# Transposes of an expert stage moved from the tensor engine to DMA, with the down product two tiles behind the gate

## What was changed

The rows are loaded by a transposing DMA straight from `xrow_dram` into `xgT` (128 x 512 f16), and their target and weight (8 bytes a row) by a plain DMA into `xm`. ScalarE and VectorE write `h` row by row as f16 halves into `hr`: the high half, 704 columns, and behind it the low half, with the last 64 columns of the low half first, so that the 1,408 columns are eleven whole blocks of 128. Two transposing DMAs a tile bring `hr` into `hT`, five blocks when the high half is there, six when the low half is. The block that holds both remainders (64 rows of high, 64 of low) meets the last 64 rows of the down weights, which stand twice in their block, so it takes two matmuls instead of three and the down product 17 instead of 18. TensorE has no transposes left in this stage; it does `gate_up` of tile i and then `down` of tile i - 2. The order of the loop changes from groups of four and eight tiles to six tiles, a loop of eight, and a rest. All transposing DMAs are issued by SP, in this order for step i: rows of tile i, target and weight of tile i, high block and low block of tile i - 2. `hr` and `hT` have two buffers, `xgT` four.

```diff
-        xg = view(4 * ROW // 2).rearrange("p (b w) -> p b w", b=4)
-        xgh = xg.bitcast(F16)
-        xgT = view(512, F16).rearrange("p (b n) -> p b n", b=2)
-        sg = view(2 * 768).rearrange("p (b n) -> p b n", b=2)
-        h32 = view(2 * 768).rearrange("p (b n) -> p b n", b=2)
-        hh = view(768, F16).rearrange("p (b n) -> p b n", b=2)
-        hl = view(768, F16).rearrange("p (b n) -> p b n", b=2)
+        xgT = view(1024, F16).rearrange("p (b q t) -> p b q t", b=4, q=4)
+        xm = view(8 * 2).rearrange("p (b w) -> p b w", b=8)
+        sg = view(2 * FF).rearrange("p (b n) -> p b n", b=2)
+        hr = view(2 * FF, F16).rearrange("p (b n) -> p b n", b=2)
+        hT = view(2 * FF, F16).rearrange("p (b c t) -> p b c t", b=2, c=HB)
...
+        def tile_of(u, j, lag):
+
+            i = u * 8 + j
+            return i, not isinstance(i, int) or 0 <= i - lag < NS
+
+        def nth(u, j, lag, of):
+
+            return u * (8 // of) + ((j - lag) // of + 1)
...
-            def load(t, j):
-                if isinstance(t, int) and 4 * t + j >= NS:
-                    return
-                if pos(t * 16):
-                    eng.wait_ge(s_y_out[j], t * 16)
-                eng.dma_start(xg[:, j, :], xrow_dram[ds(t * (4 * P) + j * P, P), :]).then_inc(s_xg_in[j], 16)
+            def load(u, j):
+
+                i, live = tile_of(u, j, 0)
+                if not live:
+                    return
+                if pos(i - 3):
+                    eng.wait_ge(s_gup, i - 3)
+                rows = ds(i * P, P)
+                eng.sem_inc(s_transpose_turn, 1)
+                eng.dma_start_transpose(xgT[:, j % 4, :, :], xrow_dram[rows, 0:256].bitcast(F16)).then_inc(s_xgT_in[j % 4], 16)
+                if pos(i - 7):
+                    eng.wait_ge(s_y_out[j % 4], 16 * nth(u, j, 8, 4))
+                eng.dma_start(xm[:, j % 8, :], xrow_dram[rows, 256:258]).then_inc(s_xm_in[j % 8], 16)
+
+            def transpose_h(u, j):
+
+                i, live = tile_of(u, j, 2)
+                if not live:
+                    return
+                eng.wait_ge(s_hhi, i - 1)
+                if pos(i - 3):
+                    eng.wait_ge(s_yp, i - 3)
+                eng.sem_inc(s_transpose_turn, 1)
+                eng.dma_start_transpose(hT[:, j % 2, 0:FC, :], hr[:, j % 2, 0:FC * P]).then_inc(s_hT_in[j % 2], 16)
+                eng.wait_ge(s_hlo, i - 1)
+                eng.sem_inc(s_transpose_turn, 1)
+                eng.dma_start_transpose(hT[:, j % 2, FC:HB, :], hr[:, j % 2, FC * P:HB * P]).then_inc(s_hT_in[j % 2], 16)
+
+            def tile(u, j):
+                if j >= 4:
+                    load(u, j)
+                transpose_h(u, j)
...
+            def scatter(u, j):
+                i, live = tile_of(u, j, 2)
+                if not live:
+                    return
+                eng.wait_ge(s_yev, i - 1)
                 eng.sem_inc(s_scatter_turn, 1)
-                q = (j + 3) % 4
-                eng.indirect_dma_start(y_dram, bass.IndirectOffsetOnAxis(ap=xg[:, q, 256:257].bitcast(U32), axis=0),
-                                       yy[:, q, :], None).then_inc(s_y_out[q], 16)
+                eng.indirect_dma_start(y_dram, bass.IndirectOffsetOnAxis(ap=xm[:, (j - 2) % 8, 0:1].bitcast(U32), axis=0),
+                                       yy[:, (j - 2) % 4, :], None).then_inc(s_y_out[(j - 2) % 4], 16)
...
-                for q in range(4):
-                    l = nc.tensor.transpose(PSH[6][:, q * P:q * P + P], xgh[:, j, q * P:q * P + P], ident16[:, :])
-                l.then_inc(s_xgTp, 1)
...
+            def gate_up(u, j):
+
+                i, live = tile_of(u, j, 0)
+                if not live:
+                    return
+                e = expert(j)
+                eng.wait_ge(s_xgT_in[j % 4], 16 * nth(u, j, 0, 4))
+                if pos(i - 1):
+                    eng.wait_ge(s_hmul, i - 1)
+                for c in range(EB):
                     cols = slice(c * 512, min(c * 512 + 512, GUW))
                     for k in range(DK):
                         w = [GU[:, ds(e, 1), k, h, cols].rearrange("p a n -> p (a n)") for h in range(2)]
-                        xs = [xgT[:, par, (k * 2 + h) * P:(k * 2 + h + 1) * P] for h in range(2)]
-                        l = three(GUP[:, par, cols], xs[0], xs[1], w[0], w[1], k == 0, k == DK - 1)
-                    return l
-
-                if not isinstance(i, int) or i < NS:
-                    eng.wait_ge(s_xgT_ready, i + 1)
-                    if pos(i - 1):
-                        eng.wait_ge(s_hhi, i - 1)
-                        eng.wait_ge(s_hlo, i - 1)
-                    gate_up(0)
-                if not isinstance(i, int) or i >= 1:
-
-                    if pos(i):
-                        eng.wait_ge(s_hmul, i)
-                    for c in range(FB):
-                        l = nc.tensor.transpose(GUP[:, last, c * P:c * P + P], h32[:, last, H0[c]:H0[c] + P], ident32[:, :])
-                    l.then_inc(s_hTp, 1)
-                if not isinstance(i, int) or i < NS:
-                    gate_up(1)
-                    gate_up(2).then_inc(s_gup, 1)
-                    if not isinstance(i, int) or i + 1 < NS:
-                        xt(t, j + 1)
-                if not isinstance(i, int) or i >= 1:
-
-                    if pos(i):
-                        eng.wait_ge(s_hhi, i)
-                        eng.wait_ge(s_hlo, i)
-                    if pos(i - 1):
-                        eng.wait_ge(s_yev, i - 1)
-                    if isinstance(i, int) and i == 1:
-                        eng.wait_ge(s_so_ready, B)
-                        eng.wait_ge(s_wd_pool, 1)
-                    eng.wait_ge(s_wdlo, e1 + 1)
-                    for c in range(FB):
-                        w = [WD[:, ds(e1, 1), h, c, :].rearrange("p a n -> p (a n)") for h in range(2)]
-                        l = three(PS[:, 7, 0:D], hh[:, last, c * P:c * P + P], hl[:, last, c * P:c * P + P], w[0], w[1], c == 0, c == FB - 1)
-                    l.then_inc(s_yp, 1)
+                        xs = [xgT[:, j % 4, k * 2 + h, :] for h in range(2)]
+                        l = three(GUP[:, j % 2, cols], xs[0], xs[1], w[0], w[1], k == 0, k == DK - 1)
+                l.then_inc(s_gup, 1)
+
+            def down(u, j):
+
+                i, live = tile_of(u, j, 2)
+                if not live:
+                    return
+                e, par = expert(j - 2), j % 2
+                eng.wait_ge(s_hT_in[par], 32 * nth(u, j, 2, 2))
+                if pos(i - 3):
+                    eng.wait_ge(s_yev, i - 3)
+                if isinstance(i, int) and i == 2:
+                    eng.wait_ge(s_so_ready, B)
+                    eng.wait_ge(s_wd_pool, 1)
+                eng.wait_ge(s_wdlo, e + 1)
+                o = YP[:, par, :]
+                w = [[WD[:, ds(e, 1), h, c, :].rearrange("p a n -> p (a n)") for h in range(2)] for c in range(FB)]
+                for c in range(FC):
+                    three(o, hT[:, par, c, :], hT[:, par, FC + 1 + c, :], w[c][0], w[c][1], c == 0, False)
+                nc.tensor.matmul(o, hT[:, par, FC, :], w[FC][0], start=False, stop=False)
+                nc.tensor.matmul(o, hT[:, par, FC, :], w[FC][1], start=False, stop=True).then_inc(s_yp, 1)
+
+            def tile(u, j):
+                gate_up(u, j)
+                down(u, j)
...
-                    for c in range(FB):
-                        l = nc.tensor.transpose(GUP[:, last, c * P:c * P + P], h32[:, last, H0[c]:H0[c] + P], ident32[:, :])
-                    l.then_inc(s_hTp, 1)
...
-            def tile(t, j):
-                i, par, last = t * 4 + j, j % 2, (j + 1) % 2
-                if not isinstance(i, int) or i >= 1:
-
-                    if pos(i):
-                        eng.wait_ge(s_hTp, i)
-                    if pos(i - 2):
-                        eng.wait_ge(s_yp, i - 2)
-                    act(hh[:, last, :], GUP[:, last, 0:768], ACT.Copy).then_inc(s_hhi, 1)
-                if not isinstance(i, int) or i < NS:
+            def tile(u, j):
+                i, live = tile_of(u, j, 0)
+                if live:
                     eng.wait_ge(s_gup, i + 1)
+                    act(sg[:, j % 2, :], GUP[:, j % 2, 0:FF], ACT.Silu, scale=1.0 / ES).then_inc(s_silu, 1)
+                    eng.wait_ge(s_hmul, i + 1)
                     if pos(i - 1):
-                        eng.wait_ge(s_hmul, i - 1)
-                    act(sg[:, par, 0:FF], GUP[:, par, 0:FF], ACT.Silu, scale=1.0 / ES).then_inc(s_silu, 1)
+                        eng.wait_ge(s_hT_in[j % 2], 32 * nth(u, j, 2, 2))
+                    act(hr[:, j % 2, 0:FF], sg[:, j % 2, :], ACT.Copy).then_inc(s_hhi, 1)
...
-            def xev(i, j):
-                eng.wait_ge(s_xgTp, i + 1)
-                if pos(i - 1):
-                    eng.wait_ge(s_gup, i - 1)
-                v.tensor_copy(xgT[:, j % 2, :], PSH[6][:, 0:512]).then_inc(s_xgT_ready, 1)
...
```

(125 more changed lines are left out.)

## The program it belongs to

```python
def _L0_ffn_ref(hidden_states, gate_w, w_in_gate, w_in_up, w_out, bias):
    ...
    for e in range(N_EXPERTS):
        g = jnp.einsum('td,fd->tf', x, w_in_gate[e])
        u = jnp.einsum('td,fd->tf', x, w_in_up[e])
        h = jax.nn.silu(g) * u
        y = jnp.einsum('tf,df->td', h, w_out[e])
        out = out + routes[:, e, None] * y
    out = out + bias
    return out.reshape(B, S, D)
x = L0_attn_hidden_states
xn = _layernorm(x, axis=-1)
s = _L0_attn_ref(xn, ...)
g = _silu(_L0_ffn_ref(xn, ...))
x = x + s * g
```

## Baseline

| | |
|---|---|
| median of 3 runs | 861.63 us (861.57 to 863.67) |
| the profiled execution: its own time, its span | 863.13 us, 861.4 us |
| busy over the span: TensorE, VectorE, ScalarE, GpSimd | 736.9, 600.7, 467.8, 365.0 us |
| 630 to 820 us (30 or so tiles), 190 us: TensorE, VectorE, ScalarE, GpSimd busy | 186.97, 79.96, 45.60, 27.92 us |
| the same stretch: granted clock of TensorE, busy share of the 16 DMA engines, rate | 1.00, 0.13, 40 GB/s |

### Profiler output for the unedited kernel

The page is one execution under the profiler, slowest core; times in us unless marked ns, Lnnn a source line. Parts: engine busy times, 40 slices in busy tenths (PEclk is TensorE's granted clock), DMA queues, the critical chain, the costliest instruction groups (busy, mean ns, idle before and its releaser), DMA issues. The chain is left out here.

```text
span 861.4 us, 20044 instructions
## 1 busy us (share of the span) xinstructions
PE 736.9 (86%) x6338; PEld 591.1 (69%) x6339; DVE 600.7 (70%) x1381; ACT 467.8 (54%) x1376; POOL 365.0 (42%) x420
## 2 busy tenths in 40 slices
PE   0637898999999999999999998579999999999930
PEld 0525687888888888888888887446666667666620
DVE  6897778888888888888888888565344444434426
ACT  2824676777787777777777777452222222222211
POOL 3765776444444545444444577711111111111115
PEclk9987999999999999999999999879999999999985
DMA  9511231101110100111011111542111111111165
GB/s 316 209 35 44 75 126 58 36 13 46 46 33 12 46 33 16 42 46 34 12 46 46 35 48 34 209 165 93 41 44 39 37 43 43 37 38 46 33 216 193
DMA packets 25447, 59.46 MB, mean 69 GB/s; under 512 B 3585, under 2 KB 12929, under 8 KB 25153
## 3 DMA queue, kind: packets, MB, share of 16 engines
q1 hardware_dynamic: 20656, 47.63, 16.2%
q0 software_dynamic: 3744, 10.27, 3.3%
q10 hardware_dynamic: 1008, 1.07, 0.5%
HBM read 42.66 MB, written 16.29 MB: 68 GB/s over the span
## 5 line engine op out<-in xcount | busy, mean ns | idle before, releaser
L661 PE MATMUL PS<-W,WK 128*128 128x256 f16 (+1 forms) x618 | 169.9, 275 | 2.7 <-DVE WK L1471 2.1
L662 PE MATMUL PS<-W,WK 128*128 128x256 f16 (+1 forms) x618 | 169.7, 275 | 0.0
L663 PE MATMUL PS<-W,WK 128*128 128x256 f16 (+1 forms) x618 | 169.6, 274 | 0.0
L645 POOL DMA_INDIRECT y_dram<-WK x39 | 37.5, 961 | 229.8 <-DVE WK L1492 225.8
L661 PE MATMUL PS<-WK 128*128 128x256 f16 (+1 forms) x448 | 116.8, 261 | 16.9 <-ACT WK L1011 13.2
L603 POOL TENSOR_TENSOR rm<-ms,half_c 128x2 f32<-128x2 f32 x64 | 45.4, 709 | 191.5 <-DVE ms L1398 191.3
L663 PE MATMUL PS<-WK 128*128 128x256 f16 (+1 forms) x448 | 117.0, 261 | 0.0
L662 PE MATMUL PS<-WK 128*128 128x256 f16 (+1 forms) x448 | 116.9, 261 | 0.0
L1011 ACT ACTIVATE WK<-PS,ngm 128x128 f32<-128x128 f32 (+1 forms) x256 | 105.3, 442 | 20.2 <-DVE ngm L1343 20.2
L661 PE MATMUL PS<-WK,W 128*128 128x256 f16 x384 | 107.3, 280 | 3.7 <-issue 2.7
L662 PE MATMUL PS<-WK,W 128*128 128x256 f16 x384 | 107.5, 280 | 0.0
(11 more groups left out here) (191 smaller groups left out, 1854.3 us busy)
## 6 DMA issues: line engine op xcount, KB each, us to landing
stage<-in_wgu SPq DMA_DIRECT2D x16, 704.0 KB, 4.0
WK<-xrow_dram SPq DMA_DIRECT2D x39, 129.0 KB, 2.1
GU<-in_wqkv SPq DMA_DIRECT2D x4, 1024.0 KB, 14.1
GU<-y_dram SPq DMA_DIRECT2D x8, 512.0 KB, 7.0
stage<-in_wd SPq DMA_DIRECT2D x4, 768.0 KB, 4.6
W<-in_wd SPq DMA_DIRECT2D x4, 768.0 KB, 6.7
GU<-in_x SPq DMA_DIRECT2D x4, 512.0 KB, 8.7
s_dram<-WK SPq DMA_DIRECT2D x8, 256.0 KB, 2.2
```

Source lines behind the costliest of these rows:

```text
L645: eng.indirect_dma_start(y_dram, bass.IndirectOffsetOnAxis(ap=xg[:, q, 256:257].bitcast(U32), axis=0), yy[:, q, :], None).then_inc(s_y_out ...
L661: nc.tensor.matmul(o, ah, bh, start=first, stop=False, **kw)
L662: nc.tensor.matmul(o, al_, bh, start=False, stop=False, **kw)
L663: return nc.tensor.matmul(o, ah, bl, start=False, stop=last, **kw)
```

## Timing with the edit

Faster: a run takes 3.3% less time than it did.

The changed kernel takes 833.16 us (median of four runs, 831.89 to 834.23), the kernel before 861.6 us: a ratio of 0.9665, 95% interval 0.9643 to 0.9687. The forecast was 826 us. The profiled execution has a span of 830.1 us, 31.3 us under the one before.

A forecast was written before the change was run, and what follows sets the result against it. TensorE was taken to set the pace of the expert stage: 861.6 - 42 for work removed + 4 given back at the end = 824 us, with 2 us for uneven landings 826 us, range 819 to 920.

The forecast's parts named there:

- lag of two tiles: Middle of expert stage: 10.8 us between gate and down product covers some 4 us of elementwise work and a landing.
- The gain per tile: Expert stage, TensorE: ten transposes and one down matmul leave each tile, 1.07 us a tile, 42 us over 39 tiles.
- The tail: End of stage: last tile's halves through two DMAs turn 2.13 us wait into 5 to 7; 4 us given back.
- The rival: Expert stage: transposing DMAs run one behind another, 7.8 us a tile, about 917 us; slower has chance 0.40.

## Afterwards

### Why the prediction was right, and where it was off by 7 us

**The main cause.** The changed kernel is faster, 833.16 us against 861.6, because TensorE set the pace of the expert stage and ten transposes a tile left it: a steady tile went from 6.41 to 5.42 us. This is shown and not only read from the traces. With ten idle transposes put back on TensorE, and the transposing DMAs and the lag of two tiles kept, the kernel took 864.7 us, beside 863.46 us for the kernel before on that chip. The later down product and the 17th matmul alone therefore do not carry the gain.

**The gain per tile came out right in sum, with two errors that cancel.** The forecast took 0.66 us for six float32 transposes, 0.3 us for four f16 ones and 0.11 us for a matmul, 1.07 us together, from a tile of 6.49 us. That tile followed an idle gap, and its f16 transposes held TensorE for 0.29 us; in the steady tiles before they took 0.22 us, a tile took 6.41 us, and the steady gain is 0.99 us. On the other side four gaps in which the tensor queue had stood idle, one in every eight tiles (3.0 us in 180 us), are no longer seen; with the slower tile behind each they had cost 4.0 us, a term that the forecast put at nothing. Why they went was not tried. From the fifth tile to the last silu the stage is 38.3 us shorter, 37.7 us of it in 34 whole tiles: 33.7 us at 0.99 us each, and these 4.0 us. That the forecast's 1.07 us a tile nearly gives this sum is luck.

**The tail came out right in sum, and part of that is luck.** The forecast added 4 us because the last tile's halves go through two DMAs, with a wait of 5 to 7 us instead of 2.13. From the last silu to the last weighing the kernel takes 11.1 us instead of 7.0. The wait was 4.22 us only, below the forecast's 5, with one more down product than before standing ahead of it on TensorE. From the last silu to the last down product it is 3.1 us more, and the other 1.0 us is that down product itself, at a granted clock that fell to 0.70 and then 0.50.

**The step that failed: the claim that a lag of two tiles, 10.8 us, covers the halves' way through the DMAs, with the gain counted for all 39 tiles.** The sum gave the first four tiles 4.3 us of gain; they lost 4.2 us, and these 8.5 us are more than the 7 us by which the forecast missed. In the middle the lag covers a landing of 2.7 us. The first tile has no down products between its gate matmuls and its own down product: 8.35 us after its last gate matmul TensorE was ready for the product (568.00 to 576.35 us), not 10.8, and the halves alone took until 574.0 us. And at the start of the stage the DMA queue is not in its steady state. SP had just issued 768 KB of down weights and 2,048 KB of attention rows, and the first transposed halves went out behind them on the same queue: issued at 578.93, landed at 587.75 us, 8.8 us instead of 2.8. TensorE stood for 11.6 us, and then ran the first down product at the lower of its two clock levels (granted 0.50), 3.6 us instead of 1.86. With only the 2,048 KB load issued about 10 us earlier, ahead of SP's wait, so that it fills a stretch in which the DMA engines had moved nothing (572 to 576 us), the wait was 6.35 us and the kernel took 826.17 us, 0.9565 of the kernel before against 0.9665. With the last load of down weights moved behind the first halves as well, the wait was 2.94 us and the first gate matmul of the fifth tile came 24.0 us after that of the first, against 35.1 us in the changed kernel and 29.2 us with the large load moved alone. The kernel took 824.82 us, which is no clear further step: the trace loses 2.3 us again in the next two tiles, and why stays open. The profile before already held the load: the same 2,048 KB stood in it at 576.27 us and took 10.7 us to land. No DMA lay between the gate and the down product there, and TensorE had no wait for one.

**The rival was priced by the wrong thing.** The rival outcome was that the transposing DMAs run one behind another at the pace of a plain load, 7.8 us a tile, and a slower kernel had a chance of 0.4. They overlap: three are issued in 5.42 us and each lands in 2.7 to 2.8 us. At 114 GB/s and a DMA busy share of 0.55 (640 to 785 us) nothing in the middle waits for them. The limit that is near is SP's issue: from 600 to 780 us, 33 tiles, SP waits 20.2 us for the high half, 0.6 us a tile, so its own work is about 5.42 - 0.6 = 4.8 us. With the same bytes cut into five transposing DMAs a tile and not three, SP needed 7.24 us a tile and the kernel took 903.28 us. A slower kernel was near, then, by way of SP's issue, and the change stayed clear of it by 0.6 us a tile.

The Trainium skill, "VectorE: DVE Perf Modes", section "The three transpose paths", gives 1,309 ns for a 128x128 transpose of bf16 by DMA and 390 ns on TensorE. Taken end to end, an estimate from that figure is 15 x 1.309 = 19.6 us a tile. The trace disagrees with such a reading: 15 blocks pass in every 5.42 us, and a TensorE transpose of f16 costs 0.055 us in a stream of four (0.22 us for four, in the steady tiles of the kernel before).

The Trainium skill, "DMA: Bandwidth & Descriptors", section "Queues, rings and completion order", says that SP owns one ring on each of the DMA engines and that descriptors are consumed in ring order. The 8.8 us landing behind the large load, and its shrinking once that load went out earlier, agree with it.

### What to carry to other kernels

Where one engine is never idle, the distance between starts of what leaves it, times the number of tiles, is most of the gain; take it from the timeline and not from the busy column, and from several tiles, as one that follows a gap can differ (6.49 us here beside 6.41). When a DMA is put between two products, also look at what already stands in its queue at the first tile: a large load that TensorE never waited for can become a wait, and issued earlier, into an idle stretch of the queue, it cost less. The first tile of a lagging pipeline also has less work between its two products than the others (8.35 us here and not 10.8). Count the DMAs on the issuing engine before the bytes: here three transposing DMAs a tile fitted and five with the same bytes did not.

### What the runs showed of the hardware

- A transposing DMA kept SP's sequencer for 1.19 to 1.24 us whether it moved two, four, five or six blocks of 128x128 f16, against 0.34 to 0.58 us for the small plain load beside it and 0.33 us for the plain load of 129 KB in the kernel before (medians for the transposing and the 129 KB loads). Blocks are nearly free in issue, and DMAs are not.
- With the 2,048 KB load just ahead and the DMA engines at a share of 0.91 to 1.16, the issue itself stretched: 4.29 and 2.94 us for DMAs that otherwise take 1.2 us.
- Transposing packets are small. From 640 to 780 us the changed kernel moved 12.69 MB in 55,674 packets at 48.2% of the engines' time on SP's queue, about 85 us of engine time per MB; the kernel before moved 3.44 MB of plain rows at 7.3% from 640 to 820 us, about 61 us per MB. The changed kernel's queue also carried rows of 8 bytes, which these figures don't separate.
- After 11.6 us without a matmul TensorE's clock was granted at 0.50, and the down product that followed took 3.6 us instead of 1.86. After 6.35 us, with the large load issued earlier, it was again 0.50 and 3.46 us; after 2.94 us, with both loads moved, it was 1.00 and 1.95 us.
